# A graph and expert network on one core: VectorE's order beside the first aggregation, denser head steps beside the second, and stores awaited behind routing

**Profile.** How to read it: one execution, slowest core, us unless ns; L and a number is a source line. 1 busy time by engine, 2 the same in 40 slices (tenths; PEclk the granted TensorE clock), 3 DMA queues, 4 the chain that set the end, 5 groups by cost and what they waited for, 6 DMA issues and landing times.

```text
span 3497.7 us, 49634 instructions
## 1 busy us (share of the span) xinstructions
PE 2834.8 (81%) x13479; PEld 2082.7 (60%) x13479; DVE 2415.6 (69%) x6173; ACT 1322.0 (38%) x3306; POOL 2239.4 (64%) x2178
## 2 busy tenths in 40 slices
PE   5777777788888887998899677777777777699999
PEld 4444444566666665665788344445454444489998
DVE  5687788888888887664677566666766766554443
ACT  4444556677777663333111111111111111145554
POOL 1677767777777754400566677777777777256666
PEclk9899878999999999998999778888888888799999
DMA  5333323333333334533566444444444444433443
GB/s 168 101 102 102 92 80 96 101 102 101 103 100 100 102 104 134 156 135 111 156 198 212 118 125 145 135 135 135 138 135 135 134 136 129 69 57 62 68 67 59
DMA packets 209830, 405.70 MB, mean 116 GB/s; under 512 B 48261, under 2 KB 131806, under 8 KB 209296
## 3 DMA queue, kind: packets, MB, share of 16 engines
q0 software_dynamic: 124624, 303.07, 33.5%
q1 hardware_dynamic: 78736, 93.04, 8.0%
q10 hardware_dynamic: 6192, 6.29, 0.6%
HBM read 316.98 MB, written 88.96 MB: 116 GB/s over the span
## 4 chain that ended last, share of the span: by engine, by line
PE 55%; DVE 21%; issue 11%; DMA 5%; ACT 3%; POOL 3%; DVEq 2%; POOLq 0%; ACTq 0%
PE bank L777 15%; DVE acc_or_weights L744 7%; PE bank L2219 6%; PE bank L1813 6%; PE bank L2228 5%; PE bank L1531 5%; DMA ring_or_weights<-scaled_and_whole_rows,item_other_node 4%; PE bank L1302 4%; PE bank L1975 3%; DVE normed L982 2%; POOL ring_or_weights L791 2%; PE bank L1546 2%; PE bank L1101 2%; DVE normed L987 1%; PE bank L1026 1%
## 5 line engine op out<-in xcount | busy, mean ns | idle before, releaser
L791 POOL DMA_INDIRECT ring_or_weights<-gather_table,item_other_node x830 | 861.6, 1038 | 297.2 <-issue 166.9
L744 DVE TENSOR_TENSOR acc_or_weights<-bank,acc_or_weights 128x257 f32 (+1 forms) x1660 | 702.4, 423 | 482.0 <-PE bank L777 392.7
L791 POOL DMA_INDIRECT ring_or_weights<-scaled_and_whole_rows,item_other_node x830 | 792.4, 955 | 255.5 <-issue 176.5
L777 PE MATMUL bank<-ring_or_weights 128*128 128x256 f32 x1660 | 615.8, 484 | 280.2 <-DVE acc_or_weights L744 138.8
L777 PEld LDWEIGHTS bank<-ring_or_weights 128*128 128x128 f32 x1660 | 319.5, 226 | 531.1 <-issue 356.6
L777 PE MATMUL bank<-ring_or_weights,normed 128*128 128x257 f32 x1660 | 517.6, 412 | 113.2 <-DVE acc_or_weights L744 47.5
L777 PEld LDWEIGHTS bank<-ring_or_weights,normed 128*128 128x128 f32 x1660 | 294.8, 200 | 233.7 <-issue 188.5
L1101 PE MATMUL bank<-acc_or_weights,normed 128*98 128x256 f32 x782 | 266.0, 423 | 144.7 <-ACT acc_or_weights L1089 140.5
L736 DVE TENSOR_SCALAR ring_or_weights<-iota_row,item_local_node,item_weight 128x128 f32<-128x128 f32 x830 | 299.7, 361 | 5.4 <-issue 5.4
L1084 ACT ACTIVATE acc_or_weights<-iota_row,ring_or_weights 128x128 f32<-128x128 f32 x782 | 285.8, 391 | 7.0
L1012 ACT ACTIVATE normed<-normed,edge_records_by_src 128x64 f32<-128x64 f32 x784 | 209.4, 341 | 177.8 <-DVE normed L987 173.6
(11 more groups left out here) (357 smaller groups left out, 4555.5 us busy)
## 6 DMA issues: line engine op xcount, KB each, us to landing
hidden_rows<-normed SPq DMA_DIRECT2D x49, 512.0 KB, 2.7
ring_or_weights<-gather_table,item_other_node POOLq DMA_INDIRECT x830, 2.8
ring_or_weights<-scaled_and_whole_rows,item_other_node POOLq DMA_INDIRECT x830, 2.8
acc_or_weights<-in_L_ffn_Wd SPq DMA_DIRECT2D x8, 1024.0 KB, 5.7
acc_or_weights<-in_L_ffn_W SPq DMA_DIRECT2D x16, 512.0 KB, 7.0
gather_table<-normed SPq DMA_DIRECT2D x7, 896.0 KB, 4.1
hidden_rows<-x_rows SPq DMA_DIRECT2D x7, 896.0 KB
gather_table<-normed SPq DMA_DIRECT2D x24, 258.0 KB, 3.5
```

What stands on the lines that cost most here:

```text
L744: v.tensor_tensor(into, bank[i % nbank][:, 0:width], into, ALU.add).then_inc(added, 1)
L777: m.matmul(bank[i % nbank][:, 0:width], lhsT=hot, rhs=ring[:, i % RING, 0:width], start=True, stop=True).then_inc(sum_made, 1)
L791: g.indirect_dma_start(ring[:, i % RING, 0:D], None, table, IndirectOffsetOnAxis(ap=gidx[:, i:i + 1], axis=0)).then_inc(ring_in[i % RING], 16)
```

**Old kernel.**

| | us |
|---|---|
| median of 3 runs (3495.09 to 3496.56) | 3496.45 |
| the profiled execution | 3499.61 |
| its span | 3497.7 |
| busy: TensorE / VectorE / GpSimd / ScalarE | 2834.8 / 2415.6 / 2239.4 / 1322.0 |
| first layer's items, about | 116 to 1263 |
| second layer's items, about | 1946 to 3005 |

**Computes.**

```python
x = x + gnn0(norm(x), src, dst)       # (f @ W)[src] summed by dst, / max(degree, 1), + f, batch norm, relu
x = x + ffn0(norm(x))                 # gelu(x @ W1 + b1), gate of 8, the best expert's H @ Wd[e] + bd[e], times its probability
x = x + gnn1(norm(x), src, dst, w)    # row = src, col = dst, self loops; deg = sum of weights by row
#   dinv = rsqrt(deg); h7 = sum_by_row((x @ W)[col] * dinv[row] * w * dinv[col]) + b; relu(h7 @ W1 + b1) @ W2 + b2
x = x + ffn1(norm(x))                 # gate of 8, two best experts, relu(x @ W1[e] + b1[e]) @ W2[e] + b2[e], softmax of the two
```

**Patch.** In the first layer: the register read for the next eight items stands at item 8k + 1 behind the eight one-hots, where it stood at item 8k ahead of the add. (The second layer shares that loop.) `place_by_src` awaits the copy before last ahead of its copy, where it awaited its own copy behind it. `spread_edges` is cut in two: the rows' one-hot stays at the batch's item, the lanes and their product follow one item later. In the second layer MARGIN is 9 instead of 12 and STEP 2 instead of 3; both the order and the test for lateness use MARGIN. In `ffn1_vector` the wait for the stores of normalised rows moves behind the routing; ScalarE gets such a wait behind its wait for routing, GpSimd keeps its own.

```diff
--- before.py
+++ after.py
@@ -59,8 +59,8 @@
 G7 = 7
 G2 = 2
 HALVES = 33
-MARGIN = 12
-STEP = 3
+MARGIN = 9
+STEP = 2
 HEADS = -(-T // G2)
 HIGH, LOW = 7, 8
 DIGITS = 16
@@ -750,14 +750,21 @@
         else:
             one_hots(0)
         regs = {}
+
+
+        def read_offsets(k):
+            i = k * 8
+            regs[k] = reg_values(ENG.DVE, toff[i // P:i // P + 1, i % P:i % P + min(8, ITEMS - i)], (T - 1 + l) * AW)
+
+        read_offsets(0)
         for i in range(ITEMS):
             if l and i + 2 < ITEMS:
                 one_hot(i + 2)
             if not l and i % HOTS == 1 and (i // HOTS + 1) * HOTS < ITEMS:
                 one_hots(i // HOTS + 1)
+            if i % 8 == 1 and (i // 8 + 1) * 8 < ITEMS:
+                read_offsets(i // 8 + 1)
             beside(i)
-            if i % 8 == 0:
-                regs[i // 8] = reg_values(ENG.DVE, toff[i // P:i // P + 1, i % P:i % P + min(8, ITEMS - i)], (T - 1 + l) * AW)
             if i:
                 add_sums(l, i - 1, width, nbank, regs)
         add_sums(l, ITEMS - 1, width, nbank, regs)
@@ -935,10 +942,11 @@
 
     def place_by_src(r, t):
         g0, ng = ROUNDS[r]
+        if t < T - 1:
+            v.wait_ge(mask_used, r * (T + 1) + T - 1 - t)
         v.wait_ge(mask_made, r * T + T - t)
         v.copy_predicated(by_group(pos_r, ng), by_group(mask_of(ng, t).bitcast(U16), ng),
                           tg(first_at[r], ng)[:, t, :].unsqueeze(2).broadcast_to([P, ng, GW1])).then_inc(mask_used, 1)
-        v.wait_ge(mask_used, r * (T + 1) + T - t)
 
     def rank_in_group(g0, ng, k):
         near = kt1[:, g0 * GW1:(g0 + ng) * GW1].rearrange("p (g e) -> p g e", e=GW1)
@@ -974,13 +982,17 @@
     def group_bank(n):
         return bank[4 + (n % 2 if n * GB >= SLOW else 0)]
 
-    def spread_edges(b):
+    def spread_rows(b):
         cols = batch_columns(b)
         n = cols.stop - cols.start
         if b >= 2:
             v.wait_ge(spread_summed, b - 1)
         v.tensor_tensor(row_hot[:, b % 2, 0:n, :], iota[:, :].unsqueeze(1).broadcast_to([P, n, P]),
                         row_of[:, cols].unsqueeze(2).broadcast_to([P, n, P]), ALU.is_equal)
+
+    def spread_lanes(b):
+        cols = batch_columns(b)
+        n = cols.stop - cols.start
         if b >= 2:
             v.wait_ge(spread_scaled, b - 1)
         lane = lane_hot[b % 2]
@@ -1062,12 +1074,16 @@
                 vs.then(v.memset(pos_r, float(P * LO)))
             if 0 <= k < T:
                 place_by_src(r, T - 1 - k)
+            if k == T:
+                v.wait_ge(mask_used, r * (T + 1) + T)
             if T <= k < T + GW1 - 1:
                 rank_in_group(g0, ng, k - T + 1)
             if k == T + GW1 - 1:
                 places_known(r)
+        for b in batches_due(i - 1):
+            spread_lanes(b)
         for b in batches_due(i):
-            spread_edges(b)
+            spread_rows(b)
 
     def beside_first_scalar(i):
         at = i - SUMS_AT
@@ -2110,10 +2126,9 @@
         v.wait_ge(best_done, 2 * HEADS)
         v.tensor_copy(chosen[:, 0:T], best_at1[:, :, 0])
         vs.then(v.tensor_copy(chosen[:, T:2 * T], best_at1[:, :, 1]))
-        for k in range(3):
-            v.wait_ge(hid_stored[k], 16 * (hid_stores(k) + len(range(k, HEADS, 3))))
         v.wait_ge(g_tr, HEADS)
         route_vector(1, KD * HID1)
+        normed_rows_stored(v)
         v.wait_ge(ew_in, EW)
         regs = {}
         for i in range(SLOTS1 + 1):
@@ -2143,6 +2158,11 @@
                                 ALU.mult).then_inc(f_out, 1)
 
 
+    def normed_rows_stored(q):
+        for k in range(3):
+            q.wait_ge(hid_stored[k], 16 * (hid_stores(k) + len(range(k, HEADS, 3))))
+
+
     def second_choices_vector(i):
         if i == 2:
             route_counts(2)
@@ -2180,6 +2200,7 @@
         regs = {}
         s.wait_ge(ew_in, EW)
         s.wait_ge(routed, 4)
+        normed_rows_stored(s)
         hold_weights(0, regs)
         for i in range(SLOTS1 + 2):
             if i < SLOTS1:
@@ -2248,8 +2269,7 @@
 
     def ffn1_gpsimd():
         g.wait_ge(routed, 4)
-        for k in range(3):
-            g.wait_ge(hid_stored[k], 16 * (hid_stores(k) + len(range(k, HEADS, 3))))
+        normed_rows_stored(g)
         g.wait_ge(x_stored, 16 * (TOKEN_STORES + HEADS))
         for i in range(NX - 1):
             gather_slot(i)
```

**Predicted.** GpSimd's gathers set the pace, with true slot waits of 30.3 us in the first layer. First layer -28 and second layer -7 make -35, so 3461.5 us was forecast, range 3443 to 3486.

**Outcome.** Run time went down by 1.1%.

The changed kernel takes 3459.16 us (median of 4 runs, 3454.71 to 3462.9) against 3496.51 for the one before on the same chip: a ratio of 0.9893, 95% interval 0.9876 to 0.9911. Forecast were 35 us less, measured are 37. The profiled execution took 3462.9 us, its span 3461.2 against 3497.7.

What follows compares the result with a forecast made beforehand.

Steps and rivals of the forecast that it cites:

- GpSimd's rest of 0.305 us a gather: Edge aggregation: GpSimd always rests 0.305 us between gathers; only idle time above that, 30.3 us in layer one, is winnable.
- The first layer, -28 forecast: First layer's edge aggregation: GpSimd's 30.3 us of slot waits vanish, 2 us are given back, leaving 28 us saved.
- The 2 us given back for longer gathers: Edge placing, first layer: blocking VectorE instructions fall into less time, costing 10% of that stretch's 15 us gather excess.
- 29 + 18 + 10 + 42 us of VectorE's time: First layer: VectorE time freed by copy waits, reads in placing, reads in spreading, and add-behind-add waits, some 100 us.
- The reads' 28 us: First layer: register reads hidden behind the one-hots free VectorE of 18 us in placing and 10 in spreading.
- the adds' 42 us: Spreading, first layer: 149 fewer adds directly behind an add, 0.28 us each, free VectorE of 42 us.
- What is late next: First layer after the change: remaining 70 us become VectorE waiting for TensorE, which waits for gathers.
- Second layer, -7 forecast: End of second layer: closer steps save 5.2 us, steps among matmuls cost 1.2, the moved store wait saves 3.3.
- The charge of 1.2 us: Second layer's end: steps 3 to 5 of the last pair between the last matmuls cost 1.2 us, bounds 0 and 3.4.
- Longer gathers (0.16): Rival, spreading: gather excess grows from 0.11 to 0.15 us, costing 19 us, 3480 in all; chance 0.16.
- shorter ones (0.10): Rival, spreading: gather excess falls from 0.11 to 0.07 us, gaining 18 us, 3443 in all; chance 0.10.
- The late lanes: Rival, spreading: later lanes leave 1.3 us of room; if exceeded, 49 us lost, 3510 in all; chance 0.08.

Runs made afterwards that it cites:

- stores alone: The kernel before with only the wait for the normed rows' stores moved behind routing: 3496.12 us, 0.9986.
- split alone: The kernel before with only the lanes taken one item behind the rows: 3498.21 us, 0.9993.
- steps alone: The kernel before with only MARGIN 9 and STEP 2 in the second layer: 3492.16 us, 0.998.
- split put back: The changed kernel with the lanes alone put back with the rows, register reads and copy's wait still moved: 3472.73 us, 0.9930.
- numbers in PSUM: The changed kernel with the row numbers that VectorE's comparisons read copied to a PSUM bank at item 340: 3424.53 us, 0.9778.
- reads alone: The kernel before with only the register reads moved behind the eight one-hots: 3495.35 us, 0.9984.
- neither, with the copy's wait, steps and stores moved: The changed kernel with both register reads and lanes back in their old places: 3454.61 us, 0.9874.
- reads put back: The changed kernel with the register reads alone back behind the side work, lanes still one item later: 3458.2 us, 0.9890.

**Why the prediction was right, point by point.**

**The bound.** GpSimd's rest of 0.305 us a gather as the measure of a true wait held in every kernel: the idle time fell by 30.5 us, where 30.3 could be won, and no kernel went below it.

**The first layer, -28 forecast, -25.9 measured.** The 2 us given back for longer gathers were 4.1, at the head of the layer as well (1001 ns before the placing against 989) and not only in the placing (1031 against 1023), and the first gather was 0.9 us late.

**Its parts.** Here my working was right in sum and misleading in detail. I added 29 + 18 + 10 + 42 us of VectorE's time and let the sum bring VectorE below GpSimd. The 29 alone do that by my own figures: 1.46 - 29/199 = 1.31 us an item in the placing against GpSimd's 1.33. I should have asked for the smallest part that suffices. The reads' 28 us bought 19.5 us of idle time by themselves, and gathers 19.5 us longer; the adds' 42 us bought nothing. They were too large as well: I priced 149 neighbours at 0.28 us, but the adds held up by the add before fell by 96 (174 to 78), 27 us at that price. And I took a stretch's whole length per item as VectorE's need, 1.37 us in the spreading, although VectorE stood waiting for TensorE's sums for 19.7 us of it (620 to 1250), so that its need was less. The working held the blocking of gathers fixed at 10% of one stretch's excess; it depends on where VectorE's instructions fall, and the reads' place moved it in the spreading.

**The semaphore's cost.** The Trainium skill (VectorE: DVE Perf Modes, "The DRAIN you can't avoid") reports a chain of copies that took as long with a semaphore after each as with one at the end. I read that as saying that the copy's wait is free; the same section also says that a next instruction which is not held starts earlier. The run with only this wait moved is 31 us faster, and the pair of copy and add went from 0.93 to 0.69 us: the measurement decides against my reading and agrees with what the section adds.

**What is late next.** I said that VectorE would wait for TensorE, and TensorE for the gathers. VectorE's waits for TensorE did grow, but by 43 us and not by 70, and all of it in the rows' one-hot (46.1 us, before 0.9), which waits for the spreading's matmul and not for a gather.

**Second layer, -7 forecast.** The last add to the second cast: 6.32 instead of 11.97 us, -5.65 for the -5.2. The stores: -3.3, as said, alone and in the change. The charge of 1.2 us for steps among the last matmuls can't be seen: from the last gather's start to the last add it is 15.0 us in the change, 14.7 in the profile before, but 16.7 and 16.8 in the runs with the stores alone and the split alone, which have the old steps. With the new steps it is 16.0 us with the steps alone, and 14.6 in the run with the split put back. That stretch scatters by 2 us whatever the steps are, so that the bounds of 0 and 3.4 stand untested. The gathers' stretch of this layer is 1.1 us shorter, and routing 0.3. From the end of the last add to routing it is 6.1 us, where I had said 7 to 8; my own terms, 15.1 - 5.2 - 3.3, give 6.6. The two layers' parts come to 25.9 + 8.9 us, with some 2 us in small pieces to the 36.5 of the spans.

**The rivals.** Longer gathers (0.16) and shorter ones (0.10) did not come in the change, where the mean in the spreading went from 1062 to 1064 ns. The longer ones came in two of the experiments, at 1102 and 1104 ns between 620 and 1190 us, and cost 14 to 20 us: its price was about right. The late lanes did not come at one item (TensorE's waits for ScalarE fell from 140.5 to 58.7 us in the layer) and did at two: by these two runs the room left at one item lies between nothing and an item's 1.37 us, which is all that they say of my 1.3. The upper end of the range, 3486, is 3 us above what its terms give (3461.5 + 19 + 2.2).

**What to carry to other kernels.**

Find the engine whose rest between two instructions has a fixed floor, count how much idle time it has above that floor, and ask which single part of an edit is enough to remove it: everything more that is freed elsewhere is only room, worth nothing until that engine gets faster. Then look at the length of the bounding instructions themselves: here a PSUM operand for the engine beside it gave as much again as all five parts, though only with two of them in place that had been worth nothing until then. And run the parts one by one, since one of them may give back what another gains.

**What the runs showed of the hardware.**

*A gather is held up by a VectorE instruction with two inputs in SBUF, not by one with an input in PSUM.* I counted in the traces which VectorE instruction ran just behind each gather's start (643 to 1177 us), and whether the gather took over 1.0 us. Before: 33 of 35 with the one-hots, 59 of 83 with the rows, 38 of 51 with the product, 13 of 48 with the lanes, and 0 of 95 with the add, which reads PSUM. With the numbers in PSUM: 0 of 44, 0 of 88 and 0 of 55 with the same comparisons (one-hots, rows, lanes), 30 of 53 with the product, which keeps two SBUF inputs. The Trainium skill (SBUF — State Buffer, "Who interferes with whom") says that two SBUF inputs contend with a GpSimd instruction that reads SBUF and at most one doesn't; the traces agree, in these counts. How cheap the way out is I had not expected: the comparison itself takes the same time, 684 against 684 ns for the rows between 900 and 1180 us.

*The order of instructions sets the gathers' length through phase.* With the reads moved and the split not, some gathers start right inside the one-hots, as this one of the run with the reads alone, 0.07 us in:

```profile
681.86 1.22 DVE L729 TENSOR_TENSOR normed<-iota_row,item_local_node 128x1024 f32<-128x1024 f32 x1
681.93 1.96 POOL L797 DMA_INDIRECT ring_or_weights<-gather_table,item_other_node  x1 [0.31 <-issue]
```

Between 643 and 1177 us, the gathers that begin beside a one-hot take together 12.7 us more than 0.945 each in the kernel before, 27.0 with the reads alone and 27.1 with the split put back; those that begin in its first 0.3 us are 8, 18 and 17. That is all of what the gathers grew in this stretch (by 13.8 and 13.3 us against before).

| 643 to 1177 us | gathers | over 1.0 us | over 1.3 us | sum beyond 0.945 us |
|---|---|---|---|---|
| before | 386 | 169 | 22 | 47.4 |
| neither, with the copy's wait, steps and stores moved | 389 | 174 | 24 | 47.1 |
| reads alone | 379 | 166 | 52 | 61.2 |
| split put back (reads, no split) | 379 | 164 | 51 | 60.7 |
| reads put back (split, no reads) | 389 | 140 | 68 | 48.3 |
| the change (both) | 387 | 148 | 57 | 49.9 |

So the split makes the delays fewer and longer, the reads without it longer only. The reads' effect came twice, alone and with the copy's wait moved, so it isn't chance. Why the phase settles so is open: no run varied it by itself.
